# One rotary attention layer with its steps in another order on all five engines

### Which function is being tuned?

```python
# x: (8, 512, 128). The sequence of blocks:
# x + 0.5*moe, x + mamba (2 layers), x + 0.5*moe, x + 0.5*ffn, x + cell, x + 0.5*ffn
# "ffn" is two of these layers (DEPTH = 2), so the layer below runs four times:
def _layer(x, wqkv, qs, ksc, wo, lg, lb, w1, b1, w2, b2):
    h = shift_token(x)
    q, k, v = jnp.split(h @ wqkv, 3, axis=-1)        # 8 heads of 64
    q = l2norm(q) * qs
    k = l2norm(k) * ksc
    q, k = rotary_xpos(q, k)
    o = local_attention(q, k, v)                     # windows of 64, each sees itself and the one before
    x = x + o @ wo
    h = shift_token(x)
    h = (h - mu) / jnp.sqrt(var + 1e-05) * lg + lb
    a, g = jnp.split(h @ w1 + b1, 2, axis=-1)        # 341 columns each
    return x + (a * gelu(g)) @ w2 + b2
```

### What does the change do?

The functions keep their bodies. The lists of steps at the end of the tensor, scalar, vector, gpsimd and sync functions of layer_phase get another order. Three copies go from ACT to DVE by the tables at the top: the copy of value tile 2, and the copies of attention outputs 0 and 4. No buffer or bank is moved. The diff, with little context and 16 leading blanks taken off:

```diff
@@ -58,9 +58,9 @@
 QK_SCALE = 8.0
-VALUES_BY = {"act": [1, 2], "dve": [0, 3]}
-TURNED_BY = {"act": [(0, 0), (0, 1), (3, 0), (3, 1)], "dve": [(1, 0), (1, 1), (2, 0), (2, 1)]}
-HEADS_BY = {"act": [0, 1, 4], "dve": [2, 3]}
+VALUES_BY = {"act": [1], "dve": [0, 2, 3]}
+TURNED_BY = {"act": [(0, 1), (0, 0), (3, 0), (3, 1)], "dve": [(1, 0), (1, 1), (2, 0), (2, 1)]}
+HEADS_BY = {"act": [1], "dve": [0, 2, 3, 4]}
 ROT_RING = 3
@@ -1725,15 +1725,15 @@
 swap(0, 0)
-fill(0)
 swap(1, 1)
 swap(1, 0)
+fill(0)
 swap(2, 1)
...
 swap(2, 0)
+fill(3)
 fill(2)
 swap(3, 1)
-fill(3)
 swap(3, 0)
@@ -1900,40 +1900,40 @@
 project(0, 1)
-values(0)
 project(0, 0)
 k_norm(0)
+values(0)
 project(1, 1)
-values(1)
 q_norm(0)
...
 project(2, 1)
+values(1)
 q_norm(1)
...
 values(2)
+project(3, 1)
 q_norm(2)
-project(3, 1)
+values(3)
 scores(1)
 project(3, 0)
-values(3)
 k_norm(3)
 turn(0, 0)
+q_norm(3)
 turn(0, 1)
-q_norm(3)
 scores(2)
+weigh(0)
 turn(1, 0)
-weigh(0)
 turn(1, 1)
...
 turn(2, 1)
+out_product(1, 0)
 out_product(0, 1)
-out_product(1, 0)
 weigh(2)
@@ -1954,12 +1954,12 @@
 up_product(2)
+plain_down(0)
 up_product(3)
+plain_down(1)
 up_product(4)
+plain_down(2)
 up_product(5)
-plain_down(0)
-plain_down(1)
-plain_down(2)
 plain_down(3)
@@ -2070,53 +2070,50 @@
 k_roots(0)
+square(1, 0)
+square(2, 1)
 copy_values(1)
-square(1, 0)
+k_roots(1)
 q_roots(0)
-square(2, 1)
-k_roots(1)
 q_roots(1)
...
 square(3, 1)
-copy_values(2)
+q_roots(2)
 k_roots(2)
...
 probs(1, 1)
+copy_turned(0, 1)
+copy_turned(0, 0)
 k_roots(3)
-copy_turned(0, 0)
-copy_turned(0, 1)
-q_roots(2)
 q_roots(3)
 probs(2, 0)
-copy_o(0)
 probs(2, 1)
...
 probs(3, 0)
-next_high(0)
 probs(3, 1)
 copy_turned(3, 0)
-next_high(1)
-next_high(2)
+next_high(0)
 copy_turned(3, 1)
 shift_upper(0)
-copy_o(4)
+next_high(1)
 ln_square(0)
...
 ln_square(1)
-next_high(3)
 ln_log(1)
...
 gelu_gate(2)
+next_high(2)
 gelu_gate(3)
 gelu_gate(4)
+next_high(3)
 gelu_gate(5)
@@ -2154,16 +2151,16 @@
 rotate(1, 1)
+rotate(1, 0)
 keys(1)
-rotate(1, 0)
 rotate(2, 1)
...
 rotate(3, 1)
-keys(3)
 rotate(3, 0)
...
                     split.scale_on_pool(pool)
+keys(3)
 half_sum()
@@ -2323,44 +2320,46 @@
 rotate_main(0, 1)
-copy_values(0)
+keep_k(0)
 rotate_partner(0, 0)
-keep_k(0)
 rotate_main(0, 0)
+keep_q(0)
 rotate_partner(1, 1)
 rotate_main(1, 1)
-keep_q(0)
+copy_values(0)
 keep_k(1)
 rotate_partner(1, 0)
+rotate_main(1, 0)
 keep_q(1)
-rotate_main(1, 0)
 rotate_partner(2, 1)
+rotate_main(2, 1)
 row_max(0)
 bias(0)
+rotate_partner(2, 0)
 keep_k(2)
-rotate_main(2, 1)
+copy_values(2)
+rotate_main(2, 0)
 sum_inverse(0, 0)
-rotate_partner(2, 0)
+keep_q(2)
 normalise(0, 0)
-rotate_main(2, 0)
+copy_values(3)
+rotate_partner(3, 1)
 sum_inverse(0, 1)
-normalise(0, 1)
-rotate_partner(3, 1)
-keep_q(2)
 row_max(1)
 bias(1)
-copy_values(3)
-rotate_main(3, 1)
 keep_k(3)
 rotate_partner(3, 0)
+normalise(0, 1)
+sum_inverse(1, 0)
+rotate_main(3, 1)
+normalise(1, 0)
 rotate_main(3, 0)
+sum_inverse(1, 1)
 keep_q(3)
-sum_inverse(1, 0)
-normalise(1, 0)
-sum_inverse(1, 1)
 normalise(1, 1)
...
 bias(2)
+copy_o(0)
 copy_turned(1, 0)
@@ -2380,23 +2379,24 @@
 shift_lower(0)
-next_low(1)
+copy_o(4)
 residual(1)
 shift_lower(1)
-next_low(2)
 ln_scale(0)
...
 ln_low(0)
-next_low(3)
 ln_scale(1)
...
 multiply(2)
+next_low(1)
+next_low(2)
 multiply(3)
...
 multiply(5)
+next_low(3)
 if layer == 0:
```

### What did one profiled run look like?

One profiled execution on the slowest core, in us unless ns is written; L12 is line 12 of the kernel. 1 busy time (PEld: TensorE's weight loads), 2 busy tenths in 40 slices (PEclk: granted clock), 3 DMA queues, 4 the chain that ended last, 5 costly groups with the idle time before them and its releaser, 6 DMA issues.

```text
span 619.1 us, 9750 instructions; the slowest of 8 cores (615.9 to 619.1 us)
## 1 busy us (share of the span) xinstructions
PE 569.2 (92%) x3146; PEld 368.3 (59%) x3146; DVE 497.7 (80%) x802; ACT 430.5 (70%) x1049; POOL 356.9 (58%) x316
## 2 busy tenths in 40 slices
PE   7899999999899988988999998989979978899798
PEld 4667778633334333356777785667657645676576
DVE  3998888689996899859988877887786468868964
ACT  5658777587545866286777876788586757776775
POOL 1769999359962799337799992624440105402511
PEclk8999999999999999999999999989999999899989
DMA  8950000100000000050000000460230004202300
GB/s 226 326 192 1 1 2 0 48 1 0 2 0 0 1 1 0 0 143 0 2 1 1 1 2 14 141 202 6 85 112 2 1 1 128 70 1 69 112 19 17
DMA packets 11665, 29.83 MB, mean 48 GB/s; under 512 B 2528, under 2 KB 3296, under 8 KB 10208
## 3 DMA queue, kind: packets, MB, share of 16 engines
q1 hardware_dynamic: 11472, 29.15, 15.3%
q10 hardware_dynamic: 144, 0.07, 0.0%
HBM read 16.89 MB, written 0.26 MB: 28 GB/s over the span
## 4 chain that ended last, share of the span: by engine, by line
PE 48%; DVE 23%; ACT 16%; issue 6%; POOL 5%; DMA 1%; SPq 0%; DVEq 0%; POOLq 0%; ACTq 0%
ACT Pr L2006 7%; PE banks L859 5%; PE banks L408 4%; PE banks L412 4%; PE banks L409 4%; DVE hs_mamba L1158 4%; POOL hlm L616 3%; PE banks L1807 2%; DVE mx L2214 2%; PE banks L428 2%; PE banks L1853 2%; DVE wglm L272 2%; PE banks L430 2%; PE banks L432 2%; PE banks L1897 2%
## 5 line engine op out<-in xcount | busy, mean ns | idle before, releaser
L616 POOL TENSOR_TENSOR hlm<-hm,hhm 128x512 fp32r<-128x512 f32 x88 | 120.3, 1370 | 9.8 <-ACT hhm L522 8.9
L511 ACT ACTIVATE sgm<-banks 128x512 f32<-128x512 f32 x92 | 54.9, 597 | 40.0 <-PE banks L412 39.6
L408 PE MATMUL banks<-xhm,wghm 128*128 128x512 f32 x184 | 75.0, 408 | 5.5 <-DVE gum L259 3.4
L2131 POOL TENSOR_TENSOR kf<-rot_a,rot_c 128x512 f32<-128x512 f32 x16 | 20.5, 1280 | 93.6 <-DMA rot_c<-rot_b 87.1
L1115 POOL TENSOR_TENSOR dBu_mamba<-dtu_mamba,Bs_mamba 128x1024 f32<-128x1024 f32 x30 | 70.2, 2358 | 6.3 <-ACT Bs_mamba L953 3.1
L412 PE MATMUL banks<-xlm,wghm 128*128 128x512 f32 x184 | 73.7, 400 | 0.0
L409 PE MATMUL banks<-xhm,wglm 128*128 128x512 f32 x184 | 73.3, 398 | 0.0
L259 DVE TENSOR_TENSOR gum<-banks,sgm 128x512 f32<-128x512 f32 x88 | 60.2, 685 | 15.9 <-ACT sgm L511 15.1
L1158 DVE TENSOR_TENSOR_SCAN hs_mamba<-banks,dBu_mamba 128x1024 f32<-128x1024 f32 x32 | 72.2, 2277 | 0.2
L2006 ACT ACTIVATE Pr<-banks,nb,cq 128x128 f32<-128x128 f32 x128 | 57.0, 471 | 13.0 <-DVE nb L2223 13.0
L267 DVE TENSOR_TENSOR hm<-banks,gum 128x512 f32<-128x512 f32 x88 | 59.2, 680 | 6.5 <-POOL hlm L616 4.9
(11 more groups left out here) (257 smaller groups left out, 1374.5 us busy)
## 6 DMA issues: line engine op xcount, KB each, us to landing
rot_c<-rot_b SPq DMA_DIRECT2D x64, 128.0 KB, 2.0
expert_raw<-in_experts SPq DMA_DIRECT2D x7, 1152.0 KB, 17.5
V<-V SPq DMA_DIRECT2D x28, 128.0 KB, 2.3
ffn_raw<-in_ffn SPq DMA_DIRECT2D x2, 1109.0 KB, 7.3
rot<-in_consts SPq DMA_DIRECT2D x2, 1024.0 KB, 10.8
mamba_w<-in_mamba SPq DMA_DIRECT2D x2, 696.0 KB, 15.3
ffn_vec<-in_ffn SPq DMA_DIRECT2D x2, 453.5 KB, 26.3
expert_raw<-in_experts SPq DMA_DIRECT2D x2, 192.0 KB, 4.2
```

Of the source, the lines that this page charges most:

```text
L408: pe.matmul(ps[:, bank, :], lhsT=wgh[:, s, at:at + P], rhs=xh[:, :], start=True, stop=False)
L616: pool.tensor_tensor(hl[:, j % RING, :], h[:, j % HRING, :], hh[:, j % RING, :].bitcast(F32), ALU.subtract).then_inc(low.sem, 1)
```

### How long did it take before?

| what | value |
|---|---|
| time, median of 3 (lowest to highest) | 620.42 us (620.23 to 620.56) |
| the profiled execution: its own time, its span | 621.13 us, 619.1 us |
| spans of the eight cores | 615.9 to 619.1 us |
| busy share of the span: PE, DVE, ACT, POOL | 92%, 80%, 70%, 58% |
| the chain that ended last: PE, DVE, ACT, POOL | 48%, 23%, 16%, 5% |
| 562 to 617 us (fourth layer), busy: PE, DVE, ACT, POOL | 49.59, 41.06, 38.36, 17.23 us of 55 |
| granted TensorE clock 584.3 to 588.4, 588.4 to 592.9, 592.9 to 597.0 us | 0.99, 0.63, 1.00 |

### Faster or slower?

New time over old: 1.0309, so slower.

The changed kernel takes 639.87 us (median), the kernel before in the same comparison 620.49: ratio 1.0309, 95% interval 1.0295 to 1.0323. It is slower by 19.4 us. Its profiled execution took 639.92 us with a span of 637.9 us on the slowest core (cores 630.3 to 637.9; before 615.9 to 619.1).

A forecast was written before the change was run, and what follows sets the result against it. In attention no engine was taken as full, a chain alternating over PE, DVE and ACT; in feed-forward PE alone set the pace. Gains of 5.0 us less losses of 4.6 gave 0.4 us faster: 620.0 us, range 616.6 to 623.2.

The forecast's parts named there:

- POOL's steps move earlier: Attention half: POOL's earlier steps were put at 0.3 us gained for the first bias and 0.6 for the second.
- the attention half gains about 1.1 us a layer: Attention half of the four rotary layers: all its gains together, about 1.1 us a layer, 4.4 us in all.
- the idle time of 1.28 us: Attention half, DVE before the second keep_k: with the first norm ahead of the values the idling goes, reckoned at 0.35 us.
- The four biases of the fourth layer: Attention half, DVE: first bias gains 0.3 us, second 0.6, though both can still meet a POOL step.
- PE's low clock stays at the scores of pair 2: Attention half: PE's idle time before these scores stays about the same, so the granted clock of 0.5 (1.96 us) stays.
- a busier PE keeps its clock: Alternative for pair 2 in the attention half: PE keeps its clock and the kernel ends near 616.5 us; no separate chance.
- the feed-forward half loses 0.75 us a layer to a stall: Feed-forward half: the first down product waits on PE for its input from DVE, 0.75 us a layer, 3.0 us.
- 0.5 us twice for the writes of a layer's result: End of feed-forward: layer 0's two half writes on DVE behind the last multiply cost some 0.5 us twice.
- the copy that leaves the exponentials of the first layer: First layer's attention half: a weight copy no longer stands among the exponentials, 0.6 us gained.
- the weight piece that goes behind the last multiply: End of feed-forward: the moved weight piece costs 0.6 us, once.

### Why was the prediction wrong?

The prediction was 620.0 us, nearly no change, with a range to 623.2; the kernel took 639.87 against 620.49 before, 19.4 us more. The main cause of the loss, 15.3 us of it, is one step on GpSimd (POOL) that the prediction had not looked at. The new order puts the product that finishes the keys of the last head pair behind the scaling of the next layer's rotary tables. That scaling happens only in the first of the four rotary layers, waits there for a 1024 KB transfer, and then takes 6.20 us. TensorE waited 15.9 us for the keys. With that one step put back ahead of the scaling the changed kernel took 624.58 us, and with that one step moved the kernel before went from 620.14 to 635.21 us.

Point by point:

- The prediction said that POOL's steps move earlier in the new order, and had no term for a POOL step that moves later: this is the step that failed. Some steps do move earlier: the third pair's key product began 20.2 us after the fourth layer's first projection before, and 19.4 after. The last pair's key product moved later, by 2.0 us in the fourth layer (from 26.4 to 28.4 us behind its first projection) and by 16 us in the first, from 408.23 to 424.27 us, since the scaling begins only when its tables have landed, at 418.1 us. This was to be had from the trace of before: the scaling ran at 418.57 us, the scores that need the keys at 412.88. The prediction read only the fourth layer, in which the scaling is not done, and multiplied by four.
- That the attention half gains about 1.1 us a layer was near in size, but by luck. From its first projection to its last variance product (where the feed-forward half begins) the second, third and fourth layers took 44.94, 45.15 and 45.02 us before and 44.59, 43.62 and 43.75 after, on the mean of the eight cores: gains of 0.4, 1.5 and 1.3 (1.4, 1.5 and 0.3 on the slowest cores). The large gains stand where TensorE kept its full clock, while the 1.1 us was reckoned with the low clock staying. Where the clock stayed low there is little gain: with the key product put back and the down products behind the up products, the fourth layer's half had a granted clock of 0.96 on all cores, as before, and took 45.04 us against 45.02. At the full clock the order itself is worth about 0.8 us: in the third layer two cores took 44.14 and 44.16 us in the old order with the one key product moved, five cores 43.28 to 43.37 in the changed kernel, all at 1.00. Of the single terms, the idle time of 1.28 us before the second norm product on DVE was gone. The four biases of the fourth layer gained nothing together: the second took 0.17 instead of 1.25 us, but the first 1.19 instead of 0.87 and the third 0.95 instead of 0.17, each long one ending with a step of POOL.
- That PE's low clock stays at the scores of pair 2 missed on most cores; that a busier PE keeps its clock was only an alternative beside the sum. Before, the attention half had a granted clock below 1.00 on all eight cores in the second, third and fourth layers. In the changed kernel it had 1.00 on none in the second, on five in the third and on seven in the fourth. On the slowest core it stayed low: the slow scores were those of pair 1 in the fourth layer (1.84 us) and of pair 2 in the second (1.50 instead of 1.96). With the key product put back, three of the eight cores had a granted clock of 1.000 in all of the profiled execution, which none had before (0.986 to 0.992).
- That the feed-forward half loses 0.75 us a layer to a stall, because the first down product (with w2) now stands behind the third of the six up products (with w1): the stall was there (0.65 us), but the term was too small. The first up product behind a down product takes 0.47 instead of 0.28 us, three times a layer, and there is a second wait of 0.21 us. The half took 1.4 us longer in each layer. With the down products moved between the up products in the kernel before, alone, it took 626.5 us instead of 620.4: 6.1 us, where the prediction had 4.0 (the stall four times, and 0.5 us twice for the writes of a layer's result, in two halves, behind the last multiply). Those writes cost 0.1 and 0.2 us.
- One more term, the copy that leaves the exponentials of the first layer and the weight piece that goes behind the last multiply, was put at 0.6 us each way. Neither was run by itself. In the trace with the key product put back the piece is on the chain, 0.73 us between the last multiply and those writes in the first layer. From the last variance product to the next layer's first projection that layer took 9.45 us before, 10.96 with the down products moved alone and 11.73 in the changed kernel, so about 0.8 us is left for the piece.
- The range was too narrow for what had been read. It held the uncertainty of the terms that were summed, and nothing for a moved step that was in none of them.

The numbers close on the mean of the eight cores. Its span grew from 617.5 to 633.8 us in the profiled executions, by 16.3. The attention half of the first layer took 12.9 us more (44.62 to 57.47), that of the other three 3.2 less, and the feed-forward halves 2.3, 1.4, 1.6 and 1.4 more, 6.7 together: 16.4. On the slowest core the span grew by 18.8 us, as the cores fall to the low clock a different number of times. So a part can be worth less in the time than on the mean: when the down products were put behind the up products again in the changed kernel with its key product put back, the mean of the cores fell by 3.7 us and the time by 1.6 (624.58 to 622.99), for the clock fell in more of the attention halves. Why it did is open.

### What carries over to other kernels?

When a list of steps gets a new order, go through it for each engine and ask of every step that moved later what now stands ahead of it and what that waits for, above all a transfer. Steps under a condition (only in one layer) make that layer another case: read the trace there too, not in one layer times four. A step that nobody waits for, as the table scaling was, is harmless only as long as nothing that somebody waits for stands behind it on the same engine.

### What did the runs show of the hardware?

A TensorE queue that goes back and forth between the up and the down products pays for it over the wait itself. Of the 1.4 us a layer 0.65 us was the wait for the first multiply and 0.21 us a wait ahead of the last down product; the rest is about what three first up products behind a down product cost (0.47 us each instead of 0.28).

A stretch at the low clock costs about 1.5 us in an attention half: in the second layer of the changed kernel with its key product put back and the down products behind the up products, two cores had a granted clock of 1.00 and took 43.31 us, six had 0.96 and took 44.84 to 44.88.

The cores of one execution lose the full clock a different number of times: the changed kernel with its key product put back had spans from 617.5 us (clock 1.000) to 622.7 us (clock 0.992), and the time is that of the slowest. It isn't bound to a core either: in four executions of that kernel core 0 took 619.1, 622.9, 617.1 and 618.4 us (clock 0.997, 0.989, 0.997 and 0.997). A change can thus shorten the mean of all cores by 3.7 us and move the time by 1.6 us only.
